# A vision block with a slot mixture: no normalized copy of the residuals, slots centred instead, outputs split over two engines

**Trace summary.** How to read it: one execution, slowest core, us unless ns; L and a number is a source line. 1 busy time by engine, 2 the same in 40 slices (tenths; PEclk the granted TensorE clock), 3 DMA queues, 4 the chain that set the end, 5 groups by cost and what they waited for, 6 DMA issues and landing times.

```text
span 100.0 us, 2475 instructions; the slowest of 8 cores (98.0 to 100.0 us)
## 1 busy us (share of the span) xinstructions
PE 91.0 (91%) x945; PEld 85.2 (85%) x945; DVE 68.3 (68%) x221; ACT 47.9 (48%) x118; POOL 45.1 (45%) x54
## 2 busy tenths in 40 slices
PE   5979999299999999999999999999999999979930
PEld 5969999199999999988988989999999987957720
DVE  0066874798449985835286748999997983883870
ACT  0575462948448309494563312111189775873100
POOL 4000003296994987394059944689666410000000
PEclk9999999999999999999999999999999999999995
DMA  2989999999600000000000000000000000000384
GB/s 62 205 220 272 283 292 305 328 247 337 246 13 3 0 7 0 0 3 0 0 7 0 0 0 0 3 0 7 0 3 0 0 7 0 0 7 0 106 238 138
DMA packets 4955, 8.34 MB, mean 83 GB/s; under 512 B 480, under 2 KB 4064, under 8 KB 4944
## 3 DMA queue, kind: packets, MB, share of 16 engines
q1 hardware_dynamic: 4944, 8.20, 27.6%
HBM read 6.99 MB, written 1.20 MB: 82 GB/s over the span
## 4 chain that ended last, share of the span: by engine, by line
PE 68%; DMA 9%; SPq 6%; DVE 5%; ACT 5%; issue 1%; DVEq 0%; ACTq 0%
PE bank L1025 64%; DMA x_raw<-in_x 9%; SPq L346 4%; PE bank L1191 3%; DVE h L862 2%; DVE x_lo L685 1%; ACT L580 1%; SPq L353 1%; ACT x_hi L474 1%; DVE hid_blk L856 1%; ACT hid L569 1%; DVE spec_lo L729 1%; ACT xs_t L562 1%; DVE hid L850 1%; ACT spec_hi L498 0%
## 5 line engine op out<-in xcount | busy, mean ns | idle before, releaser
L1025 PE MATMUL bank<-w_tok_hi,x_hi 128*98 128x192 f32 x96 | 23.3, 258 | 2.6 <-DVE x_lo L685 1.8
L1025 PE MATMUL bank<-w_tok_lo,x_hi 128*98 128x192 f32 x96 | 22.7, 252 | 0.0
L1025 PE MATMUL bank<-w_tok_hi,x_lo 128*98 128x192 f32 x96 | 22.7, 252 | 0.0
L1025 PEld LDWEIGHTS bank<-w_tok_hi,x_hi 128*98 128x98 f32 x96 | 15.2, 163 | 3.5 <-DVE x_lo L685 2.0
L388 POOL TENSOR_TENSOR rstd<-var,neg_halves 98x2 f32<-98x2 f32 (+1 forms) x7 | 7.6, 1080 | 17.7 <-issue 13.6
L1025 PEld LDWEIGHTS bank<-w_tok_lo,x_hi 128*98 128x98 f32 x96 | 15.0, 163 | 0.0
L1025 PEld LDWEIGHTS bank<-w_tok_hi,x_lo 128*98 128x98 f32 x96 | 15.0, 163 | 0.0
L1025 PE MATMUL bank<-w_tok_hi 128*98 128x192 f32 x97 | 14.4, 273 | 0.0
L412 POOL TENSOR_TENSOR u_spec<-v_own,v_cross 98x384 f32<-98x384 f32 x8 | 8.2, 1025 | 8.4 <-DVE v_own L751 8.0
L1025 PE MATMUL bank<-w_p,mix 96*98 96x192 f32 (+1 forms) x64 | 11.9, 327 | 0.0
L1025 PEld LDWEIGHTS bank<-w_tok_hi 128*98 128x98 f32 x97 | 10.9, 164 | 1.0 <-issue 0.9
(11 more groups left out here) (113 smaller groups left out, 203.4 us busy)
## 6 DMA issues: line engine op xcount, KB each, us to landing
x_raw<-in_x SPq DMA_DIRECT2D x5, 588.0 KB, 11.0
x_raw<-in_x SPq DMA_DIRECT2D x9, 196.0 KB, 6.1
out<-h SPq DMA_DIRECT2D x8, 147.0 KB
w_tok<-in_w_tok SPq DMA_DIRECT2D x3, 192.0 KB, 4.3
pack<-in_pack SPq DMA_DIRECT2D x1, 514.0 KB, 11.8
pack<-in_pack SPq DMA_DIRECT2D x1, 428.8 KB, 13.0
w_p<-in_w_p SPq DMA_DIRECT2D x1, 192.0 KB, 11.1
pack<-in_pack SPq DMA_DIRECT2D x1, 162.0 KB, 9.3
```

Of the source, the lines that this page charges most:

```text
L1025: return nc.tensor.matmul(dst, lhsT, rhs, start=start, stop=stop)
```

**Starting point.**

| what | before |
|---|---|
| median of 3 runs | 101.65 us (101.19 to 112.75) |
| profiled execution, its own time | 101.76 us |
| its span, slowest core (all: 98.0 to 100.0) | 100.0 us |
| PE / weight loads busy | 91.0 / 85.2 us |
| VectorE / ScalarE / GpSimd busy | 68.3 / 47.9 / 45.1 us |
| chain that ended last | PE 68%, DMA 9%, SP's queue 6%, VectorE 5%, ScalarE 5% |

**Computes.**

```python
h = patches(x) @ W_tok + b_tok                         # 196 tokens x 192, per image
h = h + circular_mix(layernorm(h))                     # 12 heads, softmax over the tokens, W_V, W_proj
X = layernorm(h)
Xn = X / (norm(X) + 1e-6)                              # unit rows
sp = slots / (norm(slots) + 1e-6) * scale              # 192 x 32 slots (8 experts x 4)
logits = Xn @ sp                                       # 196 x 32
D = softmax(logits, axis=tokens); C = softmax(logits, axis=slots)
X_tilde = D.T @ Xn                                     # 32 x 192
H = gelu(X_tilde @ W_down[expert] + b_down)            # 32 x 24
Y_tilde = H @ W_up[expert] + b_up
h = h + C @ Y_tilde
```

**Modification.** The copy `xn` and the function `unit` are gone. TensorE transposes `h1` itself as soon as an image's residual is there. The mean is taken out of the slots instead of the tokens: `center_slots` subtracts from each slot column its mean over the width. The factor `scale2` of each token is applied twice later: to the logits, as a row that `scale_rows` spreads over the partitions by a product with the identity, and to the dispatch weights as they leave PSUM (now on VectorE). `slot_inputs` gets one more column, the dispatched means, that `slots_normed` subtracts. The `+1` row of `hidden_blocks` becomes a bias of 8 ahead of the GELU, so that one VectorE instruction a group goes. Four of the eight outputs (images 1, 3, 5, 7) are summed in PSUM by two more products with the identity (`carry`) and copied out by ScalarE, which also issues the last store. All lists of calls are in a new order: embeddings 4 and 5 come ahead of `forward(0)`, the transposes are spread through the residual stage, both groups go through the softmaxes together, and 42 dummy products stand where 97 stood.

```diff
+            def center_slots():
+                pe.wait_ge(s_center, 1)
+                pe.wait_ge(s_slot, 6)
+                pe.wait_ge(s_slo, IMAGES)
+                for s in range(2):
+                    dst = A[0][0:CH, s * SLOTS:(s + 1) * SLOTS]
+                    mm(dst, center[:, :], slots_n[:, s, :], stop=False)
+                    last = mm(dst, others[:, :], slots_n[:, 1 - s, :], start=False)
+                last.then_inc(s_smean, 1)
...
-            def turn_units(n):
+            def turn_tokens(n):
...
-                        last = nc.tensor.transpose(turn_bank(n)[0:CH, at:at + HALF], xn[:, n, c, s * CH:(s + 1) * CH],
+                        last = nc.tensor.transpose(turn_bank(n)[0:CH, at:at + HALF], h1[:, n, c, s * CH:(s + 1) * CH],
                                                    ident[0:HALF, 0:HALF])
...
+            def scale_rows(n):
+                g = group_of(n)
+                b = FFN[g].index(n)
+                pe.wait_ge(s_s2, norm_of(NORMS2, n) + 1)
+                pe.wait_ge(s_xnt, FFN[g][-1] + 1)
+                for c in range(2):
+                    at = c * HALF
+                    last = mm(F[g][1][32 * b:32 * b + 32, at:at + HALF],
+                              scale2[:, n, c:c + 1].to_broadcast([HALF, 32]), ident[0:HALF, 0:HALF])
+                last.then_inc(s_row, 1)
...
+            def scaled_logits(g):
+                dve.wait_ge(s_lr, g + 1)
+                dve.wait_ge(s_row, FFN[g][-1] + 1)
+                m = 32 * len(FFN[g])
+                nc.vector.tensor_tensor(lg[g][0:m, :], F[g][1][0:m, 0:TOK], lr[g][0:m, :], ALU.mult).then_inc(s_lg, 1)
...
+                for b, n in enumerate(FFN[g]):
+                    for c in range(2):
+                        last = mm(F[g][1][32 * b:32 * b + 32, DIM:DIM + 1], d_t[g][:, c, 32 * b:32 * b + 32],
+                                  mv2[:, n, c, 0:1], start=(c == 0), stop=(c == 1))
...
-                nc.vector.tensor_scalar(hid1[g][:, :, 0:b * NP], hid[g][:, :, 0:b * NP], one, None,
-                                        ALU.add).then_inc(s_hid1, 1)
...
+            def carry(n):
...
+                for c in range(2):
+                    mm(Y[n][0:HALF, c * DIM:(c + 1) * DIM], ident[0:HALF, 0:HALF], h1[:, n, c, :],
+                       start=(c == 0), stop=False)
...
+            def output_out(n):
+                act.wait_ge(s_Y, n + 1)
+                nc.scalar.copy(h1[:, n, :, :], halves_of(Y[n], HALF, DIM)).then_inc(s_o_act, 1)
+
+            def store_last():
+                act.wait_ge(s_o_act, len(ACT_OUT))
+                act.dma_start(out_v[:, IMAGES - 1, :, :], h1[:, IMAGES - 1, :, :]).then_inc(s_stored, 16)
```

The end of TensorE's list, after the change:

```diff
+            project(7)
+            logits(0)
+            carry(1)
+            turn_tokens(6)
+            turn_tokens(7)
+            carry(3)
+            scale_rows(0)
+            scale_rows(1)
+            logits(1)
+            scale_rows(2)
...
+            scale_rows(7)
+            keep_warm(2, before_combine=True)
+            turn_logits(0)
+            turn_logits(1)
+            keep_warm(5, before_combine=True)
...
+            expert_up(0)
+            expert_up(1)
             combine(0)
```

More of the change, by code:

```diff
@@ L46 @@
 HID = DIM // NE
+BIAS_UNIT = 8.0
 FFN = ((0, 1, 2, 3), (4, 5, 6, 7))
@@ L184, in build @@
         slots_n = sb("slots_n", [CH, 2, SLOTS])
+        slots_c = sb("slots_c", [CH, 2, SLOTS])
+        center = sb("center", [CH, CH])
+        others = sb("others", [CH, CH])
         halves = sb("halves", [128, 2, 2, 2])
@@ L224, in build @@
         scale2 = sb("scale2", [HALF, IMAGES, 2])
-        shift2 = sb("shift2", [HALF, IMAGES, 2])
-        xn = sb("xn", [HALF, IMAGES, 2, DIM])
-        xn_t = [sb(f"xn_t{i}", [CH, 2, TOK]) for i in range(QI)]
+        h1_t = [sb(f"h1_t{i}", [CH, 2, TOK]) for i in range(QI)]
         groups = range(len(FFN))
+        lr = [sb(f"lr{g}", [128, TOK]) for g in groups]
         lg = [sb(f"lg{g}", [128, TOK]) for g in groups]
@@ L264, in build @@
         s_fill, s_slot, s_slotpow = [sem(n) for n in ("s_fill", "s_slot", "s_slotpow")]
+        s_center, s_smean, s_slotc, s_row, s_lr = [sem(n) for n in (
+            "s_center", "s_smean", "s_slotc", "s_row", "s_lr")]
+        s_o_act = sem("s_o_act")
         s_warm, s_chi, s_clo, s_xhi, s_xlo, s_xlo_pool, s_emb, s_h = [sem(n) for n in (
@@ L356, in _ @@
                 load_chunk(1, j)
+            load_chunk(2, 0)
             sp.dma_start(b_tok[:, :], tok_b).then_inc(s_btok, 16)
-            for j in range(NCH):
-                load_chunk(2, j)
+            load_chunk(2, 1)
+            load_chunk(2, 2)
             load_x(3)
@@ L369, in _ @@
             sp.dma_start(pack_sb[:, LATE:], pack[:, LATE:]).then_inc(s_pack, 16)
-            for n in range(IMAGES):
+            for n in range(IMAGES - 1):
                 store(n)
@@ L436, in _ @@
             rstd(0)
+            centering()
+            rstd(1)
+            patches_low(5)
+            sums(0)
+            rstd(2)
+            rstd(3)
             value_weights_low()
-            sums(0)
-            rstd(1)
-            rstd(2)
             sums(1)
             sums(2)
-            patches_low(5)
-            rstd(3)
-            slot_roots()
             rstd(4)
+            rstd(5)
             sums(3)
             sums(4)
-            rstd(5)
             rstd(6)
@@ L453, in _ @@
             sums(7)
+            slot_roots()
             crossed(0)
@@ L486, in normed @@
                 last.then_inc(s_xln, 1)
[L488 to L493, removed]
             def spectra_high(n):
@@ L525, in mixed_sine, with slots_centered, turned_tokens @@
                 nc.scalar.copy(sine[n % 2][:, :, :], odd).then_inc(s_sine, 1)
-            def turned_units(n):
+            def slots_centered():
+                act.wait_ge(s_smean, 1)
+                nc.scalar.copy(slots_c[:, :, :], halves_of(A[0], CH, SLOTS)).then_inc(s_slotc, 1)
+            def turned_tokens(n):
                 act.wait_ge(s_xt, n + 1)
@@ L530, in turned_units @@
                     act.wait_ge(s_lp, 1)
-                nc.scalar.copy(xn_t[n % QI][:, :, :], halves_of(turn_bank(n), CH, TOK)).then_inc(s_xnt, 1)
+                nc.scalar.copy(h1_t[n % QI][:, :, :], halves_of(turn_bank(n), CH, TOK)).then_inc(s_xnt, 1)
             def logits_out(g):
@@ L535, in logits_out @@
                 m = 32 * len(FFN[g])
-                nc.scalar.copy(lg[g][0:m, :], F[g][0][0:m, 0:TOK]).then_inc(s_lg, 1)
+                nc.scalar.copy(lr[g][0:m, :], F[g][0][0:m, 0:TOK]).then_inc(s_lr, 1)
             def dispatch_exp(g):
@@ L603, in _ @@
             patches_high(3)
+            patches_high(4)
             normed(0)
+            patches_high(5)
+            patches_high(6)
+            patches_high(7)
             value_weights_high()
-            patches_high(4)
-            patches_high(5)
             spectra_high(0)
@@ L638, in _ @@
             heads_exp(1)
+            slots_centered()
+            soft_out(1)
             mixed_sine(1)
-            soft_out(1)
             coefs(1)
+            turned_tokens(0)
             mixed_sine(2)
             mixed_sine(3)
+            turned_tokens(1)
             mixed_sine(4)
             mixed_sine(5)
+            turned_tokens(2)
+            turned_tokens(3)
             mixed_sine(6)
             mixed_sine(7)
[L648 to L656, removed]
+            turned_tokens(4)
+            turned_tokens(5)
+            turned_tokens(6)
+            turned_tokens(7)
             logits_out(0)
-            turned_units(4)
-            turned_units(5)
+            logits_out(1)
             dispatch_exp(0)
[L661 to L664, removed]
             dispatch_exp(1)
             combine_exp(0)
-            dispatch_out(1)
-            slots_out(0)
             combine_exp(1)
             load_table(ACT.Gelu, 1)
+            slots_out(0)
+            combine_out(0)
             slots_out(1)
             gelu(0)
-            combine_out(0)
+            combine_out(1)
+            gelu(1)
             y_out(0)
-            gelu(1)
-            combine_out(1)
             y_out(1)
+            output_out(1)
+            output_out(3)
+            output_out(5)
+            output_out(7)
+            store_last()
         @block.vector
@@ L810, in slot_max, with dispatch_out @@
                                         negate=True).then_inc(s_dmax, 1)
+            def dispatch_out(g):
+                dve.wait_ge(s_dp, g + 1)
+                dve.wait_ge(s_s2, norm_of(NORMS2, FFN[g][-1]) + 1)
+                b, im = len(FFN[g]), span(FFN[g])
+                nc.vector.tensor_tensor(d_t[g][:, :, :].rearrange("p c (b m) -> p c b m", b=b),
+                                        halves_of(F[g][0], HALF, 32 * b).rearrange("p c (b m) -> p c b m", b=b),
+                                        scale2[:, im, :].rearrange("p b c -> p c b").unsqueeze(3).to_broadcast(
```

(162 more changed lines are left out.)

143 lines of the change are left out of this document (54 added, 89 removed).

**Estimate beforehand.** TensorE was taken to bound up to about 50 us, VectorE from 57 to 77; last output from 96.3 to about 92.5, stores giving part back, end some 3.5 us earlier, a little from residuals: 97.7 us, range 95.3 to 100.6.

**Effect.** The kernel now needs 2.5% more time.

The changed kernel took 104.28 us (103.68 to 104.35, 4 runs), the kernel before 101.78 us: ratio 1.0253, 95% interval 1.0187 to 1.0318. It is slower, where 97.7 us was forecast; whether by more than 2% the interval leaves open. Times and ranges are of all executions; ratios leave out those in which the cores of one die ran longer at a lower granted clock, or that lie over 1.5% above the fastest (the 112.75 us of the kernel before is one).

What follows compares the result with a forecast made beforehand.

Steps and rivals of the forecast that it cites:

- The first half costs nothing: Up to about 50 us, bound by TensorE at real products: the new order moves the same products, put at zero.
- Transposing the raw residuals shortens group 1's way to its maximum by 2.5 to 3 us: Behind the last residual: transposes and logits run beside the statistics, second group's maximum about 82 instead of 85.0 us.
- Group 0 loses a little and doesn't set the end: Behind the last residual: the first group, its maximum taken at 81.3 us before, loses a little without setting the end.
- Two engines share the serial tail, and what is added costs under 1 us: At the end: eight output sums, 1.96 us of them ending the chain, shared by two engines; additions under 1 us.
- The stores give part back: At the end: outputs come closer together, stores drain about 6 us after a first output near 90.5; end moves some 3.5.
- The other side: Value stage, 37 to 53 us: TensorE idles, granted clock falls; 5 us lost would make it 103.9 us; slower 0.08.

**Why the prediction was wrong.**

It forecast 97.7 us, range 95.3 to 100.6; the kernel took 104.28 against 101.78 us. In what follows a group is four of a core's eight images: group 0 goes through softmax and experts first, group 1 second. Times of stages are means of the eight cores.

*The first half costs nothing: missed.* It said that the same products in another order take the same time. The first residual came 2.1 us later (59.2 against 57.1 us). TensorE is full there, so a wait moves all behind it: up to 38 us it waited 2.7 us instead of 1.6. On the slowest core it stood for 1.26 us because VectorE emptied the bank of embedding 1 only behind the low part of image 3 (the second of the two fp32r parts that its patches are split into), whose data were late, and for 0.84 us because embedding 5 was moved ahead of the products that had covered its low part's 2.75 us on GpSimd. Some 0.7 us more are the centring products in front of the first projection. With all engines' first half put back to the old order the last residual came 1.35 us earlier; but the time stayed (104.29 us), and the mean span fell by 0.4 us only. So this miss is shown as a delay, and is not shown as the cause of the time. In that run's profiled execution four cores had one store issue of 1.3 to 2.3 us and ended last, at 101.3 to 102.1 us, the others at 98.8 to 100.5, which hid a part of the gain.

*Transposing the raw residuals shortens group 1's way to its maximum by 2.5 to 3 us: right in kind, too large.* It went from 7.7 to 6.6 us behind the last residual. The sum left out that TensorE, which takes its list in order, has real products there now: VectorE waited 0.7 and 1.15 us for rows of scales that stood behind logits, transposes, identity products and dummies.

*Group 0 loses a little and doesn't set the end: the step that failed.* Its maximum went from 80.6 to 84.9 us. Before, three of its sums were made ahead of group 1's last expert product; now all eight come behind both groups. The first output starts at 94.2 instead of 91.7 us and the last ends at 98.5 instead of 96.0, with the end 2.5 us later. On the slowest core the forecast had the first output near 90.5 us, where it started at 94.2 (before at 92.4). **The main cause of the measured slowdown that the runs isolate is this pairing of the groups at the end**: the old kernel, with one call moved so that no sum is made before both groups are through, and nothing of the change in it, took 103.22 against 102.28 us beside it, ratio 1.011 (1.005 to 1.018). Its mean span grew by 1.4 us, out of 1.6 to 2.0 for the whole change, and its way from group 1's expert result to the last output from 2.9 to 4.3 us; in the changed kernel that way takes 4.7. The pairing accounts for a bit less than half of the time's 2.5% and more of the mean span. That it costs as much in the changed kernel is argued and not shown: two other orders with the groups apart again had their first output at 94.1 and 94.0 us and took 106.2 and 106.1 us, because their products waited for each other in new places. How the rest divides between the late first half, the spread between the cores and the new products is not settled.

*Two engines share the serial tail, and what is added costs under 1 us: priced too low.* Four outputs moved to ScalarE, but each costs TensorE products with the identity of 0.8 us; those of image 5 stood in front of the expert products and those of image 7 alone between the sums of images 6 and 7. From group 1's expert result to the last output it took 4.7 us, before 2.9. Moving the last of those products forward took 1.3 us off the last output and nothing off the time (104.61 us). The last output was forecast to move from 96.3 to about 92.5 us. (96.3 is where the chain of waits leaves VectorE, and VectorE's own row of five sums ends at 96.8.)

*The stores give part back: right mechanism.* Forecast were 6 us from the first store, measured 6.9, as before. The span ends 2.5 to 3.0 us after the last store is issued in every kernel with whole stores, and two paths lead to that issue within 0.5 us of each other in the changed kernel: the first output with seven issues in a row on SyncE (done at 98.6 us), and the last output with one on ScalarE (99.1 us). So a late first output and a late last one cost alike, and taking away one of the two gained nothing: with a second queue for half the stores the kernel took 104.47 us. With half the bytes it took 103.95 us. The Trainium skill's page "DMA: Bandwidth & Descriptors", section "Issuing engines are not separate DMA queues", says that transfers started by different engines end up on the same 16 DMA engines, so that a second queue saves only issue time; the trace agrees, with SyncE's issues done 1.5 us earlier and the end 0.3 us. The same page, in "Anatomy of one DMA — SWDGE (gpsimd) path", puts about 2 us of fixed cost on a transfer started from GpSimd, most of it until the write is confirmed. These stores are started from SyncE; here 2.7 us pass from the old kernel's last issue to the end of its span, with the data's own time in them.

*The other side, as named: idle TensorE in the value stage and a fallen clock.* The time moved to that side, yet not by that road: from 37 to 53 us TensorE was busy for 15.8 of 16 us on every core with the granted clock at 1.00, and on the slowest core the clock fell only at about 97.5 us. How near it was, other orders showed: with the two groups apart and 10 dummy products for 35 from the projection of image 4 on, six of eight cores got half the clock from 87 to 90 us on and the kernel took 111.4 us; with 33 dummies put back in the gaps of that same order it took 106.2 us.

**What to carry to other kernels.**

When a change reorders two groups of work, follow the first group to the end too: what leaves early hides part of a tail (sums, outputs, stores) that otherwise comes in one piece behind the last. On an engine that is full and in order, putting an eviction or a product behind one whose input is still on its way costs the whole wait, and each product that is added "for free" stands in front of somebody. And when the last output and the drain of the stores end within a microsecond of each other, taking one away shows nothing. Test them one at a time, don't conclude that neither matters, and look which store is issued last and on which engine.

**What the hardware showed that I had not expected.**

- In the order with 10 dummy products, two cores with the same list, both busy for 4.19 of 5 us from 80 to 85 us and both with single waits of 0.81 us there and 1.36 us after, were granted 0.69 and 1.00 in the next stretch: one fell and one did not. Products that nobody reads, 33 of some 90 ns each, took 5.2 us off that kernel.
- Once fallen, the clock stayed at 0.50 to the end although TensorE was counted as busy for 4.1 and 5.0 of 5 us in the stretches that followed.
- In the changed kernel a store's issue on SyncE took 0.38 to 0.52 us, but one took 1.76 us on one core and 1.70 us on another; with the old first half such an issue, of 1.3 to 2.3 us, stood on the four cores that ended last. The runs do not show why.
- The time of the slowest core and the mean of the cores don't move together: with the old front the mean span fell by 0.4 us and the slowest core's by 0.1.
